# The end of a fused attention and triangle kernel: statistics sums on GpSimd, an earlier root, stores by quad, idle products between banks

### What is the reference?

```python
x = x + attention(_gn(x))          # 96 rows of triangle attention, 4 heads
# second layer, z = _gn(x)
zn = _layernorm(z, ln_in_w, ln_in_b)
a = m * sigmoid(zn @ a_g_w.T + a_g_b) * (zn @ a_p_w.T + a_p_b)
b = m * sigmoid(zn @ b_g_w.T + b_g_b) * (zn @ b_p_w.T + b_p_b)
t = jnp.einsum('bikh,bjkh->bijh', a, b)      # the triangle product, 32 channels h
xn = _layernorm(t, ln_out_w, ln_out_b)       # mean and variance over h
gate = sigmoid(zn @ g_w.T + g_b)
x = x + gate * (xn @ z_w.T + z_b)
```

### Which lines change?

GpSimd adds all eight banks of squares and folds the four parts into one; VectorE only combines that with the squared mean. ScalarE takes the root after the fourth of its six copies. VectorE takes the inverse ahead of the first gated quad. ScalarE scales six blocks and no longer eight; VectorE scales the gates of the other two with those of quad 2. Each quad is stored by four DMAs (24 in place of 12), quads 2 to 4 from SP's queue, 0 and 1 from ScalarE's, the last from both. TensorE issues two idle products after each of the banks 3 to 6, and four after the last.

```diff
--- before.py
+++ after.py
@@ -48,7 +48,8 @@
 TRI_BANKS = C // GROUP
 FIRST_STACK = 4
 POOL_QUADS = 2
-PIECES = ((2, 3), (4, 5), (0, 1))
+SCALED_BLOCKS = 6
+LATE = QUADS - 1
 EPS = 1e-5
 INF = 1e9
 
@@ -249,6 +250,7 @@
         deviated = sem("deviated")
         tri_squared = sem("tri_squared")
         squares_added = sem("squares_added")
+        squares_halved = sem("squares_halved")
         z_gated = sem("z_gated")
         scaled_more = sem("scaled_more")
         out_more = sem("out_more")
@@ -336,11 +338,13 @@
             return 4 + q % RES_BANKS
 
         Z_AFTER = 5
+        ROOT_AFTER = 3
         W_ALL = 3 * HD + H + 6 + C
         IDLE = (40, 6, 8, 9, 28, 3, 6)
         IDLE_BANKS = (2, 6, 0)
         IDLE_FIRST = (8, 10, 20, 36)
         CONSTS = 4
+        IDLE_TRI = (2, 4)
         STAGED = 5
         ZEROED = 3
         WEIGHT_DMAS = 16 * (7 + GROUP + len(norm_rows))
@@ -364,19 +368,20 @@
 
             return banks[4 + q] if q < 4 else banks[q - 2]
 
-        def store(eng, f, quads):
-
-            at = slice(4 * quads[0], 4 * quads[-1] + 4)
-            eng.dma_start(out[0, f * BLOCKS:(f + 1) * BLOCKS][at].rearrange("b j c -> j b c"),
-                          square[:, at, f, :]).then_inc(stored, 16)
+        def store(eng, q, members_of_group):
+
+            at = slice(4 * q, 4 * q + 4)
+            for f in members_of_group:
+                eng.dma_start(out[0, f * BLOCKS:(f + 1) * BLOCKS][at].rearrange("b j c -> j b c"),
+                              square[:, at, f, :]).then_inc(stored, 16)
 
         inverse = tok[:, 3].rearrange("j b f -> j (b f)").rearrange("j (f b) -> j b f", f=GROUP)
 
-        def scale_gates(eng, q):
-
-            at = slice(4 * q, 4 * q + 4)
-            return eng.tensor_tensor(gate_sb[:, at], gate_sb[:, at], inverse[:, at].unsqueeze(3).to_broadcast([N, 4, GROUP, C]),
-                                     ALU.mult)
+        def scale_gates(eng, at):
+
+            blocks = at.stop - at.start
+            return eng.tensor_tensor(gate_sb[:, at], gate_sb[:, at],
+                                     inverse[:, at].unsqueeze(3).to_broadcast([N, blocks, GROUP, C]), ALU.mult)
 
         def add_residual(eng, q):
 
@@ -448,14 +453,10 @@
                     need(sp, stacked_more, 16 * COPIES * (g // 2))
                     stack(at, 2, stacked_more)
 
-            for n, quads in enumerate(PIECES):
-                if quads[0]:
-                    sp.wait_ge(out_ready, quads[-1] + 1 - POOL_QUADS)
-                else:
-                    sp.wait_ge(out_more, POOL_QUADS)
-                for f in range(GROUP // 2):
-                    store(sp, f, quads)
-            sp.wait_ge(stored, 16 * len(PIECES) * GROUP)
+            for q in range(POOL_QUADS, QUADS):
+                sp.wait_ge(out_ready, q + 1 - POOL_QUADS)
+                store(sp, q, range(GROUP // 2 if q == LATE else GROUP))
+            sp.wait_ge(stored, 16 * QUADS * GROUP)
 
         @block.gpsimd
         def _(pool):
@@ -517,22 +518,32 @@
 
             def add_squares():
 
-                for n in range(1, TRI_BANKS - 1):
+                for n in range(1, TRI_BANKS):
                     pool.wait_ge(tri_squared, n + 1)
                     need(pool, squares_added, n - 1)
                     pool.tensor_tensor(square_parts, squares[:, 0] if n == 1 else square_parts, squares[:, n],
                                        ALU.add).then_inc(squares_added, 1)
 
+            def sum_squares():
+
+                pool.wait_ge(squares_added, TRI_BANKS - 1)
+                pool.tensor_tensor(square_parts[:, 0:2], square_parts[:, 0:2], square_parts[:, 2:4],
+                                   ALU.add).then_inc(squares_halved, 1)
+                pool.wait_ge(squares_halved, 1)
+                pool.tensor_tensor(square_parts[:, 0], square_parts[:, 0], square_parts[:, 1],
+                                   ALU.add).then_inc(squares_halved, 1)
+
             def finish_quads():
 
                 pool.wait_ge(root_inverted, 1)
                 for q in range(POOL_QUADS + 1, QUADS):
-                    scale_gates(pool, q).then_inc(gates_scaled, 1)
+                    scale_gates(pool, slice(4 * q, 4 * q + 4)).then_inc(gates_scaled, 1)
                 for q in range(POOL_QUADS):
                     pool.wait_ge(scaled_more, q + 1)
                     add_residual(pool, q).then_inc(out_more, 1)
 
             add_squares()
+            sum_squares()
             finish_quads()
 
         @block.scalar
@@ -723,24 +734,23 @@
                 act.wait_ge(block_t, q + 1)
                 act.activation(tn_t[:, 4 * q:4 * q + 4, :].rearrange("p b j -> p (b j)"), banks[q % 4][:, 0:GN],
                                ACT.Copy).then_inc(tn_ready, 1)
-            act.wait_ge(var_ready, 5)
-            act.activation(tok[:, 2], tok[:, 1], ACT.Sqrt).then_inc(root_ready, 1)
+                if q == ROOT_AFTER:
+                    act.wait_ge(var_ready, 5)
+                    act.activation(tok[:, 2], tok[:, 1], ACT.Sqrt).then_inc(root_ready, 1)
 
             act.wait_ge(root_inverted, 1)
             for q in range(POOL_QUADS):
                 act.wait_ge(z_gated, q + 1)
-                for b in range(4 * q, 4 * q + 4):
+                for b in range(4 * q, min(4 * q + 4, SCALED_BLOCKS)):
                     for f in range(GROUP):
                         scaled = act.activation(square[:, b, f], square[:, b, f], ACT.Copy, scale=inverse[:, b, f:f + 1])
                 scaled.then_inc(scaled_more, 1)
 
-            for quads in PIECES:
-                if quads[0]:
-                    act.wait_ge(out_ready, quads[-1] + 1 - POOL_QUADS)
-                else:
-                    act.wait_ge(out_more, POOL_QUADS)
-                for f in range(GROUP // 2, GROUP):
-                    store(act, f, quads)
+            for q in range(POOL_QUADS):
+                act.wait_ge(out_more, q + 1)
+                store(act, q, range(GROUP))
+            act.wait_ge(out_ready, QUADS - POOL_QUADS)
+            store(act, LATE, range(GROUP // 2, GROUP))
 
         @block.vector
         def _(dve):
@@ -865,21 +875,16 @@
                     if n >= 2:
                         add_deviations(n - 1)
                 add_deviations(TRI_BANKS - 1)
-                total, mean_square, square_total = (moments[:, n] for n in range(3))
+                total, mean_square = (moments[:, n] for n in range(2))
                 link(dve.tensor_reduce(total, sum_parts.rearrange("j h i -> j i h"), AX.X, ALU.add))
-                link(dve.scalar_tensor_tensor(mean_square, total, -1.0 / C, total, ALU.mult, ALU.mult))
-                dve.wait_ge(squares_added, TRI_BANKS - 2)
-                dve.wait_ge(tri_squared, TRI_BANKS)
-                link(dve.tensor_tensor(square_parts, square_parts, squares[:, TRI_BANKS - 1], ALU.add))
-                link(dve.tensor_reduce(square_total, square_parts.rearrange("j h i -> j i h"), AX.X, ALU.add))
-                link(dve.tensor_tensor(square_total, square_total, mean_square, ALU.add))
-                dve.tensor_scalar(tok[:, 1].rearrange("j b f -> j (b f)"), square_total, 1.0 / C, EPS,
-                                  ALU.mult, ALU.add).then_inc(var_ready, 1)
-                gate_z(0).then_inc(z_gated, 1)
+                link(dve.scalar_tensor_tensor(mean_square, total, -1.0 / C ** 2, total, ALU.mult, ALU.mult))
+                link(dve.tensor_scalar(mean_square, mean_square, EPS, None, ALU.add))
+                dve.wait_ge(squares_halved, 2)
+                dve.scalar_tensor_tensor(tok[:, 1].rearrange("j b f -> j (b f)"), square_parts[:, 0], 1.0 / C, mean_square,
+                                         ALU.mult, ALU.add).then_inc(var_ready, 1)
                 dve.wait_ge(root_ready, 5)
                 dve.reciprocal(tok[:, 3], tok[:, 2]).then_inc(root_inverted, 1)
                 dve.wait_ge(root_inverted, 1)
-
 
             norm_front(0)
             for b in range(QUADS):
@@ -987,10 +992,11 @@
                 dve.tensor_tensor(ab.rearrange("k (f b) t h -> k f b (t h)", f=GROUP)[:, :, trio(n)],
                                   masked[n % MASKED], gates_ab[:, n % 2], ALU.mult).then_inc(ab_ready, 1)
             tri_statistics()
+            gate_z(0).then_inc(z_gated, 1)
+            dve.wait_ge(const_gated, 2 * QUADS)
+            link(scale_gates(dve, slice(SCALED_BLOCKS, 4 * POOL_QUADS + 4)))
             for q in range(1, POOL_QUADS):
                 gate_z(q).then_inc(z_gated, 1)
-            dve.wait_ge(const_gated, 2 * QUADS)
-            link(scale_gates(dve, POOL_QUADS))
             for q in range(POOL_QUADS, QUADS):
                 need(dve, gates_scaled, q - POOL_QUADS)
                 link(gate_z(q))
@@ -1267,6 +1273,8 @@
                     mm = pe.matmul(banks[4 + b % 4][0:N, n * N:(n + 1) * N], ab[:, :, 1, h], ab[:, :, 0, h],
                                    start=True, stop=True)
                 mm.then_inc(tri_done, 1)
+                if b >= 3:
```

(1 more changed line is left out.)

### What did one profiled run look like?

How to read it: one execution, slowest core, us unless ns; L and a number is a source line. 1 busy time by engine, 2 the same in 40 slices (tenths; PEclk the granted TensorE clock), 3 DMA queues, 4 the chain that set the end, 5 groups by cost and what they waited for, 6 DMA issues and landing times.

```text
span 279.4 us, 7233 instructions
## 1 busy us (share of the span) xinstructions
PE 237.3 (85%) x2580; PEld 195.4 (70%) x2580; DVE 210.9 (75%) x368; ACT 208.3 (75%) x953; POOL 144.1 (52%) x132
## 2 busy tenths in 40 slices
PE   7569793769999989999999999999979999587930
PEld 7459530757788878788877878888758866386930
DVE  4025892437999989999999989998755849959790
ACT  0374744369999989999999999999846755569490
POOL 1620000008777667777677777675600029998082
PEclk9957959598999999999999999999999999965695
DMA  9300013653444464436453554440000000000028
GB/s 153 50 3 2 1 28 102 205 191 132 159 167 166 167 216 159 159 134 207 164 202 116 174 175 167 149 147 2 2 2 0 0 2 4 0 4 0 0 42 129
DMA packets 42455, 27.12 MB, mean 97 GB/s; under 512 B 24468, under 2 KB 42420, under 8 KB 42420
## 3 DMA queue, kind: packets, MB, share of 16 engines
q1 hardware_dynamic: 31564, 25.22, 27.6%
q10 hardware_dynamic: 10856, 1.45, 3.3%
HBM read 1.36 MB, written 1.18 MB: 9 GB/s over the span
## 4 chain that ended last, share of the span: by engine, by line
PE 41%; ACT 17%; DVE 13%; SPq 8%; issue 7%; ACTq 5%; DMA 5%; POOL 2%; POOLq 1%; DVEq 0%
ACT maps L667 11%; PE psum L1197 5%; SPq L434 5%; DMA u_st<-u_split 5%; PE psum L1074 4%; PE psum L1161 3%; PE psum L1006 3%; PE psum L1208 3%; PE psum L1164 2%; PE psum L1162 2%; PE psum L1139 2%; PE psum L1096 2%; PE psum L1267 2%; DVE shared L987 2%; SPq L413 2%
## 5 line engine op out<-in xcount | busy, mean ns | idle before, releaser
L667 ACT ACTIVATE maps<-psum,neg_max 96x96 f32<-96x96 f32 x384 | 123.6, 353 | 7.8 <-DVE neg_max L925 5.8
L493 POOL TENSOR_TENSOR maps<-maps,rden 96x768 f32<-96x768 f32 x48 | 70.4, 1467 | 79.2 <-DVE rden L935 72.8
L667 ACT ACTIVATION_READ_ACCUMULATOR maps<-psum,neg_max 96x1 f32 x384 | 83.9, 220 | 0.0
L941 DVE COPY turned<-psum 96x1024 f32<-96x1024 f32 x48 | 58.5, 1219 | 8.0 <-PE psum L1197 7.9
L925 DVE TENSOR_REDUCE neg_max<-psum 96x8 f32<-96x768 f32 x48 | 45.8, 954 | 8.8 <-PE psum L1164 8.5
L1197 PE MATMUL psum<-ident,maps 96*96 96x96 f32 x384 | 40.1, 247 | 0.0
L1161 PE MATMUL psum<-u_st,x_stack 128*96 128x384 f32 x96 | 36.6, 382 | 3.3 <-ACT maps L667 2.2
L1162 PE MATMUL psum<-bias_hi,ident_r 128*96 128x384 f32 x96 | 32.8, 341 | 0.0
L1164 PE MATMUL psum<-bias_lo,ident_r 128*96 128x384 f32 x96 | 32.7, 341 | 0.0
L1197 PEld LDWEIGHTS psum<-ident,maps 96*96 96x96 f32 x384 | 32.1, 126 | 0.0
L1208 PE MATMUL psum<-turned 128*32 128x96 f32 x768 | 25.8, 252 | 0.8 <-DVE turned L941 0.8
(11 more groups left out here) (179 smaller groups left out, 423.7 us busy)
## 6 DMA issues: line engine op xcount, KB each, us to landing
u_st<-u_split SPq DMA_DIRECT2D x96, 192.0 KB
x_stack<-shared SPq DMA_DIRECT2D x40, 96.0 KB, 2.0
maps<-in_x ACTq DMA_DIRECT2D x4, 144.0 KB, 4.6
maps<-in_x SPq DMA_DIRECT2D x4, 144.0 KB, 4.0
x_stack<-shared SPq DMA_DIRECT2D x4, 144.0 KB, 2.1
out_y<-maps SPq DMA_DIRECT2D x6, 96.0 KB, 3.1
out_y<-maps ACTq DMA_DIRECT2D x6, 96.0 KB, 3.4
bias_lo<-gate_sb SPq DMA_DIRECT2D x24, 12.0 KB
```

The source lines that it names most:

```text
L493: pool.tensor_tensor(at, at, rden[:, rows, :].unsqueeze(3).to_broadcast([N, 2, H, N]), ALU.mult).then_inc(probs_ready, 1)
L667: e = act.activation(probs[:, k % SLOTS, n, h], bank_s[r % 4][0:N, h * N:(h + 1) * N], ACT.Exp, bias=neg_max[:, r % BODY, h:h + 1], accum_ ...
L941: dve.tensor_copy(turned[0:N, j % 2].rearrange("p r x -> p (r x)"), psum[0:N, 2 * BANK:4 * BANK]).then_inc(t_ready, 1)
```

### What were the times without the change?

| what | value |
|---|---|
| median of 3 runs | 281.68 us (279.98 to 281.94) |
| profiled execution | 281.32 us, span 279.4 us |
| busy, share of the span | PE 85%, DVE 75%, ACT 75%, POOL 52% |
| TensorE clock over the span | 0.91 of full |
| idle products (L1006), whole kernel | 186 in 24.9 us |
| output stores | 12 of 96 KB, issued between 269.92 and 275.6; the DMA engines moved 160 to 208 GB/s while they ran |

### What did the forecast say?

The last 34 us were taken to bound it: half-clock TensorE, GpSimd's adds before the root, final residuals, store drain. Root 2.6 us and VectorE's finish 1.4 earlier, plus stores by quad, put the end 3.2 earlier: 278.6 us, range 276.8 to 281.4.

### What happened to the run time?

The kernel now needs 0.56% less time.

| | before | after |
|---|---|---|
| median, 13 runs each | 281.17 us | 279.42 us (278.74 to 281.49) |
| ratio | 1 | 0.9944, 95% interval 0.9919 to 0.9969 |
| profiled execution, span | 281.32 us, 279.4 us | 279.03 us, 277.1 us |
| first triangle product | 245.68 | 245.07 |
| TensorE clock over the span | 0.91 | 0.93 |

The kernel became 0.56% faster (0.31 to 0.81%), some 1.6 us. Nothing of the change acts ahead of the triangle product, and it began 0.61 us earlier in the profiled execution; so I count times from its first matmul. Counted so, the end moved from 33.72 to 32.03 us, 1.69 us earlier, which agrees with the ratio.

What follows compares the result with a forecast made beforehand.

Steps and rivals of the forecast that it cites:

- the likeliest of its three cases: Whole kernel: chance 0.56 for faster by over 1%, 0.38 for within 1%, 0.06 for slower by over 1%.
- The clock: TensorE in the triangle product: idle products bring the clock back by about 255, before the transposes; z's first quad by 262.6.
- GpSimd's backlog hides: Triangle product: idle products first delay it by 0.5 to 1 us, which GpSimd's backlog of 1 us hides.
- the sum for the root: Inverse root: GpSimd's adds end near 261.0; VectorE step, Sqrt and 0.74 us reciprocal give 262.6, or 2.6 us earlier.
- The finish on VectorE: VectorE's last quad: half a quad more gates to scale, finish near 271.5, 1.4 us earlier.
- GpSimd's own finish: GpSimd's last residual: eight scalings less ahead of it, finish near 270.5; it was 274.0.
- The tail: Final stores: by quad they start earlier, the last carries one quad instead of two; with some queueing the end 3.2 us earlier.
- The rival: Triangle product: clock stays half, eight idle products delay the last bank 1.9 us, gains lost, 281.5 us; no separate chance given.

### Why was the prediction right or wrong?

The forecast was 278.6 us, 1.1% faster, in a range of 276.8 to 281.4. Measured were 279.42 us and 0.56%: the side and the range held, the size was twice what came, and the likeliest of its three cases (faster by over 1%) did not come.

The main cause of the gain: the stores begin 2.0 us earlier, and the second queue joins soon enough to keep them fed. Counted from the first triangle matmul, the first store was issued at 24.24 us before and at 22.21 after, and the end came 9.48 and 9.82 us later. Of the 2.0 us, 1.5 come from the new stores, as quad 2 no longer waits for quad 3, and 0.55 from the earlier computation (quad 2 is finished at 22.18 and was at 22.73).

That the new stores are needed is shown: with the old stores and all the new computation the kernel took 280.66 us, ratio 0.9992 to the kernel before (0.9968 to 1.0016), against 0.9944 for the whole change (0.9919 to 0.9969). That the new computation is needed beside them rests on the middles and on one profile. With the new stores alone the kernel took 280.32 us, ratio 0.9978 (0.9950 to 1.0005), which overlaps with the whole change's; in its profile the first store came at 23.13, but ScalarE's queue joined 2.6 us later, as GpSimd had quad 0 ready only at 25.70 (23.35 after the whole change), and the end came at 33.94, no earlier than before. So earlier results need a store that takes them by quad, and a store by quad gains by results that come early enough for both queues.

Point by point, with the forecast's figures counted from its own start of the triangle at 245.68:

- **The clock, right.** The forecast had idle products in the triangle product bring TensorE's clock back by about 255, ahead of the transposes. It came back near 250.7 and stayed: 1.00 in 252 to 258, where it had been 0.50; 24 transposes took 2.20 us and no longer 4.10, and z began at 15.76 and not at 16.63. Without the idle products the clock was 0.50 until 266, z's first quad came 1.6 us after the root, and the kernel took 280.44 us, 0.9 us more than with them by the middles of two ratios whose intervals overlap. What was argued for it was thin: the forecast went by the clock's return in the kernel before, on transposes and z, and there 10.7 us of triangle matmuls hadn't brought it back. That it is their work is shown by the runs: in the four profiles with idle products between the banks the clock came back 5.6 to 7.7 us after the first triangle matmul, in the four without them 17.3 to 19.5 us after it; the mean clock was 0.896 to 0.909 in ten runs without them, 0.907 to 0.929 in thirteen with them. It does not stay in every execution: in one of those four, that with the old stores, it fell again 0.6 us into the transposes.
- **"GpSimd's backlog hides" the slower triangle: this step failed.** The forecast let the idle products delay the banks at no cost to the root, since GpSimd is behind with its adds of squares anyway. The delay was as forecast, 1.0 us at the last bank (10.85 to 11.85). But the root came at 17.70, 1.85 us earlier and not 2.6. Without idle products it came at 17.02, 2.53 us earlier, so the sum for the root was right for a triangle without them, and they cost the root 0.68 us. It was not the backlog that gave out: GpSimd went from add to add without a wait in both kernels, and the last square lay ready 0.9 us before its add. Its adds grew longer. The last six took 7.61 us without idle products and 8.47 with them; at the slower pace VectorE's add of deviations began 0.02 us ahead of GpSimd's add in three banks, which then took up to 1.41 us and not 1.17. That was left out of the forecast.
- **The finish on VectorE, mis-sized.** Forecast 1.4 us earlier (from 27.21), measured 0.29. Of the difference of 1.1, 0.78 is the late root (16.92 forecast, 17.70 measured). The other 0.32 lies between root and finish, 8.9 us by the forecast and 9.22 measured. The residual adds grew by 0.69 there, more than that: they took 1.16, 1.08, 1.06 and 0.69 us, against 0.72, 0.84, 1.04 and 0.69 before. Each of the first three ended 0.55 us after the GpSimd instruction that was under way when it began; they now begin earlier within it.
- **GpSimd's own finish, right in the number, in part by luck.** Forecast at 270.5, which is 24.8 on this count; measured 25.04 (before 28.33). The root was 0.78 late, but from the root to this finish it took 7.35 us and not the forecast's 7.9: GpSimd's residual adds took 1.26 us each and no longer 1.71 and 1.78, as VectorE's no longer began ahead of them. GpSimd left the chain, and VectorE's last quad took its place.
- **The tail, mis-sized.** From the last residual to the end the forecast had 4.7 us (271.5 to 276.2); measured were 5.11. Single quads on one queue start slowly: 76 GB/s at first, 182 once both queues ran. Leaving one quad's four transfers out took 1.4 us off the kernel (277.96 us, by the ratios) without moving the last residual, so the bytes in flight count and not the last quad's path alone; in the profile it was 0.47 us, and how much is owed to the bytes stays open.

The sum: 3.2 us were forecast and 1.69 measured on this count; the last residual, now VectorE's, came 1.1 us later than forecast (0.78 root, 0.32 on VectorE behind it) and the tail was 0.4 us longer. The rival, a clock that stays at half while the idle products delay the last bank by 1.9 us, did not come. No run has both; with the clock at half and no idle products to delay the banks, 0.2% was left by the middle (0.9977, 0.9949 to 1.0005).

### What carries over to other kernels?

When the end of a kernel is a drain of stores, time a change by when the first store is issued and how well the queues are fed from there on; here earlier results were worth nothing measurable while the stores still took quads in pairs (ratio 0.9992). Filler matmuls between dependent stages buy the clock at the price of their own time on the producing chain: put into the sum what each chain pays, and look at the mean clock of many runs and not at one profile. An engine that never waits can still be slowed: when a change shifts which of two engines begins first, look at how long each instruction takes, and not only at what it waits for. Here three adds of GpSimd grew by a fifth, though it never had to wait for a bank.

### What did the runs show of the hardware that was not expected?

- The profile shows the triangle matmuls as one busy stretch of 10.74 us. In the kernel before TensorE's granted clock fell to 1.2 GHz 0.6 us into it, in the one without idle products 1.0 us ahead of it, and stayed there to its end in both; it rose within the stretch when idle products stood between the banks (at 250.7 in the changed kernel). With six idle products after the last bank only, nine runs fell anywhere from 276.93 to 280.76 us, with mean clocks of 0.896 to 0.926.
- At full clock a bank of four channels took no less than about 1.2 us of TensorE (253.74, where its matmuls begin, to the next idle products at 254.95), against 1.34 at half clock (10.74 us for eight): the clock hardly matters to these small products, and a great deal to the transposes (2.20 against 4.10 us).
- Of a VectorE add and a GpSimd instruction that both read two SBUF operands, the later one pays. VectorE's residual add takes 0.69 us with GpSimd idle. One that began while a GpSimd instruction was under way ended 0.55 us after it, however early it had begun: 1.06 to 1.16 us in the changed kernel, 1.52 in that with the old stores. Where VectorE's began 0.03 us ahead, it took 0.69 and GpSimd's 1.78 (kernel before), against 1.26 for the same add in the changed kernel. VectorE's gating, which reads z from PSUM, took 0.68 either way. The Trainium skill says in SBUF — State Buffer, section Who interferes with whom, that an instruction of VectorE with two SBUF inputs contends with a GpSimd instruction that reads SBUF, and that one with a single SBUF input does not, outside VectorE's 2-port modes. This trace agrees.
- SP's queue alone moved 76 GB/s with transfers of 48 KB, one issued every 0.53 us (14 in 7.44 us), and both queues 182. Without quad 0's store SP's queue was alone for 2.9 us and moved 68 GB/s. The Trainium skill, DMA: Bandwidth & Descriptors, section Issuing engines are not separate DMA queues, says that issuing from several engines saves only the issuing time, "which is usually small relative to the DMA itself". At this size it isn't small: 0.53 us to issue, against 0.27 for 48 KB at 182 GB/s.
